# Attention units in pairs in an eight-core decoder layer: two scores matmuls, then the values matmuls of the two units before

## The chip, the cores and the metric

The kernel runs on all 8 NeuronCores of one Trainium2 chip. Two cores share one of the four sequences: each computes the attention for all 512 tokens of its sequence and the last part of the layer for its own 256. The time is device microseconds of the slowest core, and the number reported is the median of the runs. Nothing is exchanged between the cores.

## The reference

One decoder layer in fp32, cut to what matters here:

```
x = x + attn(layernorm(x))            # 16 query heads of 32, one shared key/value head, causal mask
x = x + xattn(layernorm(x), w, d)     # two linear layers with int8 quantisation of rows, SiLU gate
x = x + ffn(layernorm(x))             # SiLU MLP of 1376 with routed low-rank parts, top 2 of 8

scores = einsum('bqhd,bkd->bhqk', q, k) * 32 ** -0.5, causal
attn   = softmax(scores); ctx = einsum('bhqk,bkd->bqhd', attn, v)
out    = ctx @ out_w.T + out_b
```

x is 4 x 512 x 512. Products are kept near fp32 precision by splitting each operand into a high and a low part and adding three products.

## The kernel before

The program is written by hand for each engine. One list, ORDER, names every step of the whole layer (line 207); each engine runs through this list and executes, in this order, its own part of each step that it knows (lines 432 to 435). So the list fixes the order on TensorE, VectorE, ScalarE, GpSimd and on SyncE's DMA queue at once, and an engine waits at a step although later steps of its own could go. `attention_steps` (lines 92 to 122) writes its part of the list as a table of pairs of a time in units and a step, and sorts it by that time.

The attention goes over four token tiles qt of 128 queries. These are the steps:

- `max` (qt, u): TensorE computes scores with the queries on the partitions (lines 816 and 819, mask and product), VectorE reduces them to the negative row maximum (line 1110). For qt = 3 each of the 16 heads is one unit of 512 columns.
- `rows` (qt): the maxima are transposed (line 826), copied by ScalarE (633), their low part taken by VectorE (1115), and moved by a DMA into rows of the query operand, whence the next product subtracts them.
- `scores` (qt, u): a unit is four heads and one key tile kt. TensorE computes 128 keys x 512 (line 839, on the diagonal after a mask product, line 837), ScalarE takes the exponential into one of four probs buffers (line 640). There are 4, 8, 12 and 16 units, 40 in all.
- `values` (qt, u): for each of the four heads a product of the 128 x 128 probabilities with the 32 columns of v, and one with a column block of ones for the row sums (line 854). Each writes 32 of the 128 output partitions; an fp32 product runs as two passes, so a unit is 16 matmuls.
- `sums`, `context`, `split_context` (qt, half): after half of a tile's groups VectorE takes the reciprocals (1125 to 1128) and scales (1134), ScalarE copies the high part (646), GpSimd subtracts the low part (572).
- `out` (qt): the output projection, 12 matmuls of 512 columns (lines 767 to 769) into bank 5. The first six need half 0, the last six need half 1.
- `ln2_stats`, `ln2_norm` (qt): VectorE adds and takes the statistics (1139, 1066, 1068), GpSimd the reciprocal deviation (534, 536), VectorE normalises (1072). Then `turn2`, `xmax` and `turned2` transpose the tile (871, into bank 5 as well), take its maxima (1149) and copy it out (660, 662).
- `split_small`: ScalarE copies three small weights (656), GpSimd subtracts (560). `split_wo`, `turn_w`, `wmax_of`, `turned_w` and `turn_d` (line 885), `dmax_of` (1159), `turned_d` (675, 677) prepare weights of later stages.

Banks of PSUM are handed out in rings: `max`, `rows`, `scores`, `turn_w` and `turn_d` take banks 0 to 4 in the order of the list. The context sums have two pairs of accumulators in banks 6 and 7.

Behind the attention comes the quantised product (from `amax` on), whose steps depend on the last tile's ln2 and turn2, and then the feed-forward. These steps are outside the change.

Of the kernel before, what the change touches and what calls it, by code (L numbers as in the profile page):

```python
# [62 lines left out]
SCORES_BEFORE = [sum(len(u) for u in SCORE_UNITS[:qt]) for qt in range(TT + 1)]  # L63
# [28 lines left out]
def attention_steps():  # L92

    units = [(qt, u) for qt in range(TT) for u in range(len(SCORE_UNITS[qt]))]
    maxima = [[("max", qt, u) for u in range(len(MAX_UNITS[qt]))] for qt in range(TT)]
    at = [(-100 + i, step) for i, step in enumerate(maxima[0] + maxima[1])]
    at += [(-99.9, ("split", 0)), (-100 + len(maxima[0]) + 0.5, ("rows", 0)), (-62, ("bias",))]
    early = 5
    at += [(-60 + i, step) for i, step in enumerate(maxima[2][:early])]
    at += [(-58.5, ("rows", 1))]  # L100
    at += [(0.3 + 0.5 * i, step) for i, step in enumerate(maxima[2][early:])]
    at += [(6.8, ("rows", 2))]
    at += [(7.6 + 0.68 * i, step) for i, step in enumerate(maxima[3])]
    at += [(19.6, ("rows", 3))]
    for n, (qt, u) in enumerate(units):
        at += [(n, ("scores", qt, u)), (n + 2.2, ("values", qt, u))]
    for qt in range(TT):
        end = SCORES_BEFORE[qt + 1] + 1.3
        middle = end - 2 * (qt + 1)
        for half, when in enumerate((middle, end)):  # L110
            at += [(when + 0.3, ("sums", qt, half)), (when + 0.3, ("context", qt, half)), (when + 1.8, ("split_context", qt, half))]
        for after, name in ((3.6, "out"), (6.2, "ln2_stats"), (7.6, "ln2_norm"), (8.6, "turn2"), (9.5, "xmax"), (10.3, "turned2")):
            at.append((end + after, (name, qt)))
    at += [(0.5 + i, ("split_wo", i)) for i in range(KT)]
    at += [(10, ("mlp_load",)), (12, ("split_small",))]
    for i in range(TT):
        at += [(26.5 + 2 * i, ("turn_w", i)), (27.7 + 2 * i, ("wmax_of", i)), (28.6 + 2 * i, ("turned_w", i))]
    for i in range(TT // 2):
        at += [(41.3 + 0.1 * i, ("turn_d", 2 * i)), (43.5 + 0.1 * i, ("dmax_of", 2 * i)), (43.6 + 0.1 * i, ("turned_d", 2 * i))]
    at += [(43.8, ("wmax",))]  # L120
    for _, step in sorted(at, key=lambda a: a[0]):
        yield step
# [82 lines left out]


ORDER = [*first_steps(), *attention_steps(), *mlp_steps(), *feed_forward_steps()]
MAX_COUNT = {step[1:]: n + 1 for n, step in enumerate(step for step in ORDER if step[0] == "max")}

# [1241 lines left out]
```

## Time and profile before

| | us |
|---|---|
| median of 3 runs | 256.19 |
| lowest, highest | 254.93, 263.03 |
| span of the profiled execution, slowest core (7) | 254.2 |
| spans of the other cores | 247.6 to 251.2 |
| busy on core 7: TensorE, VectorE, ScalarE, GpSimd | 199.8, 154.5, 110.7, 85.4 |
| chain that ended last: TensorE, VectorE, ScalarE | 48%, 28%, 10% |

The profiled execution has no time of its own apart from its span. The median lies 2.0 us above that span and the lowest run 0.7 us above it. The attention stage runs from about 38 us (the first maxima) to 118 us (the last values matmul). A busy TensorE can still be one that runs at half its clock, so the granted clock is to be read beside it. In the rows of the timeline the duration of a matmul includes its way through the array; what one costs in a stream is the distance between two starts.

### The profile page before, as it was taken

Reading aid. Unit: us, or ns where it says so; the run is one execution under the profiler, and the core shown is the slowest. Engines: PE = TensorE matmul, PEld = TensorE weight load, DVE = VectorE, ACT = ScalarE, POOL = GpSimd, SP = SyncE. Lnnn points to the kernel's source line nnn. Section 1 sums busy time; section 2 is a strip of 40 time slices with the busy share of each in tenths; the row PEclk is TensorE's granted clock in tenths of the full one; section 3 lists DMA queues with packets and bytes.
Section 4 is the critical chain, followed back from the end, with each engine's and each line's share of the span. In section 5 each row is a group of like instructions: output and inputs, shape, how many; then the busy total and the mean of one; then the engine's idle time right before and its main releaser. Section 6 shows DMA issues by size and latency. Waiting matters only on the chain.

```text
span 254.2 us, 4133 instructions; the slowest of 8 cores (247.6 to 254.2 us)
## 1 busy us (share of the span) xinstructions
PE 199.8 (79%) x1608; PEld 155.1 (61%) x1608; DVE 154.5 (61%) x314; ACT 110.7 (44%) x225; POOL 85.4 (34%) x95
## 2 busy tenths in 40 slices
PE   0699949899979989998332843395999998969994
PEld 0577739667646646666222512275899987859982
DVE  2726797984994353443559987877243533676633
ACT  2327994553533267475481515250112314856210
POOL 3760009961161021101179631747000004645200
PEclk9999985999985899999855775557899999998998
DMA  6898220001600000002997000000000049900002
GB/s 155 261 236 278 44 44 3 3 3 38 214 4 0 0 5 3 0 3 71 348 283 234 5 0 0 0 3 0 0 3 0 1 136 372 344 7 0 0 3 83
DMA packets 6503, 20.24 MB, mean 80 GB/s; under 512 B 1388, under 2 KB 2476, under 8 KB 4852
## 3 DMA queue, kind: packets, MB, share of 16 engines
q1 hardware_dynamic: 6340, 19.92, 25.2%
q8 instruction: 13, 0.21, 0.4%
q10 hardware_dynamic: 144, 0.07, 0.1%
q14 instruction: 6, 0.05, 0.1%
HBM read 18.05 MB, written 0.52 MB: 73 GB/s over the span
## 4 chain that ended last, share of the span: by engine, by line
PE 48%; DVE 28%; ACT 10%; DMA 6%; issue 4%; POOL 2%; SPq 1%; DVEq 0%; POOLq 0%; ACTq 0%
PE banks L767 8%; PE banks L854 7%; PE banks L768 7%; PE banks L769 7%; PE banks L839 3%; PE banks L819 3%; DMA wqkv_raw<-wqkv 3%; DMA raw<-ffn 3%; DVE negm L1110 3%; ACT qst L624 3%; PE banks L816 2%; DVE stack L453 2%; DVE xn L1072 2%; PE banks L837 1%; ACT high L706 1%
## 5 line engine op out<-in xcount | busy, mean ns | idle before, releaser
L585 POOL TENSOR_TENSOR low<-raw,high 128x512 fp32r<-128x512 f32 x22 | 30.3, 1402 | 73.4 <-ACT high L706 73.3
L640 ACT ACTIVATE probs<-banks 128x512 f32<-128x512 f32 x40 | 23.7, 598 | 32.8 <-PE banks L839 32.7
L1110 DVE TENSOR_REDUCE negm<-banks 128x1 f32<-128x384 f32 (+3 forms) x44 | 26.2, 637 | 14.3 <-PE banks L819 14.1
L767 PE MATMUL banks<-xT_h,high 128*128 128x256 f32 x88 | 25.3, 288 | 1.4 <-POOL low L585 1.4
L768 PE MATMUL banks<-xT_l,high 128*128 128x256 f32 x88 | 24.9, 283 | 0.0
L769 PE MATMUL banks<-xT_h,low 128*128 128x256 f32 x88 | 24.8, 282 | 0.0
L706 ACT ACTIVATE high<-raw 128x512 fp32r<-128x512 f32 (+1 forms) x33 | 19.0, 640 | 5.6 <-DMA raw<-ffn 5.5
L819 PE MATMUL banks<-kst,qst 97*128 97x128 f32 (+3 forms) x64 | 20.7, 394 | 0.0
L767 PEld LDWEIGHTS banks<-xT_h,high 128*128 128x128 f32 x88 | 16.8, 190 | 2.7 <-issue 2.2
L572 POOL TENSOR_TENSOR hT_l<-cx,hT_h 128x256 fp32r<-128x256 f32 x8 | 5.8, 729 | 37.3 <-ACT hT_h L646 37.3
L854 PE MATMUL banks<-probs,v 128*32 128x128 f32 x320 | 17.5, 291 | 0.7 <-ACT probs L640 0.7
L839 PE MATMUL banks<-qst,kst 99*128 99x512 f32 x40 | 17.9, 449 | 0.0
L816 PE MATMUL banks<-mask_r 128*128 128x128 f32 (+2 forms) x44 | 14.8, 337 | 3.5 <-ACT qst L628 2.6
L768 PEld LDWEIGHTS banks<-xT_l,high 128*128 128x128 f32 x88 | 16.7, 190 | 0.2
L854 PE MATMUL banks<-probs,ones 128*32 128x128 f32 x320 | 16.7, 282 | 0.0
L769 PEld LDWEIGHTS banks<-xT_h,low 128*128 128x128 f32 x88 | 16.7, 190 | 0.0
L1098 DVE SCALAR_TENSOR_TENSOR qst<-banks,bq_sb,qst 32x512 fp32r<-32x512 f32 x16 | 11.9, 746 | 7.1 <-ACT qst L624 6.6
L816 PEld LDWEIGHTS banks<-mask_r 128*128 128x128 f32 x44 | 9.6, 219 | 7.8 <-ACT qst L628 2.7
L854 PEld LDWEIGHTS banks<-probs,v 128*32 128x32 f32 x320 | 6.5, 109 | 12.7 <-issue 9.7
L624 ACT ACTIVATE qst<-banks,bq_sb 32x512 fp32r<-32x512 f32 x16 | 10.9, 681 | 6.9 <-PE banks L769 6.5
L819 PEld LDWEIGHTS banks<-kst,qst 97*128 97x128 f32 x64 | 13.4, 234 | 0.6
L748 ACT ACTIVATE hd_h<-hd 128x256 fp32r<-128x256 f32 x11 | 4.6, 418 | 16.5 <-DVE hd L1332 16.5
(211 smaller groups left out, 501.0 us busy)
## 6 DMA issues: line engine op xcount, KB each, us to landing
raw<-ffn SPq DMA_DIRECT2D x11, 1060.0 KB, 8.9
wqkv_raw<-wqkv SPq DMA_DIRECT2D x4, 288.0 KB, 8.2
x<-x SPq DMA_DIRECT2D x4, 256.0 KB, 4.9
wo_raw<-wo SPq DMA_DIRECT2D x1, 1024.0 KB, 9.1
w_raw<-w SPq DMA_DIRECT2D x1, 1024.0 KB, 8.9
qst<-qst SPq DMA_DIRECT2D x3, 256.0 KB, 2.9
ga_raw<-ga SPq DMA_DIRECT2D x1, 512.0 KB
d_raw<-d SPq DMA_DIRECT2D x1, 512.0 KB, 9.8
```

The costliest lines, as they stand in the source:

```text
L585: pool.tensor_tensor(low[i][:, a:b], raw[i][:, a:b], high[i][:, a:b].bitcast(F32), ALU.subtract).then_inc(lo_ready, 1)
L624: act.activation(qst[0:HD, GROUP * e + j, :], bank("q", e)[rows, :], ACT.Identity, bias=bq_sb[rows, e:e + 1]).then_inc(q_hi, 1)
L640: act.activation(probs[:, (n - 1) % PROBS, :, :], bank("scores", qt, u).rearrange("p (h q) -> p h q", q=P), ACT.Exp, scale=SCALE).then_inc ...
L706: act.activation(high[i][:, a:b], raw[i][:, a:b], ACT.Copy).then_inc(hi_ready, 1)
L767: pe.matmul(to, w_hi, m_hi, start=start, stop=False, skip_group_check=True)
L768: pe.matmul(to, w_hi, m_lo_, start=False, stop=False, skip_group_check=True)
L769: return pe.matmul(to, w_lo, m_hi, start=False, stop=stop, skip_group_check=True)
L816: pe.matmul(diagonal, mask_r[:, 0, :], mask_r[:, 1:2, :].to_broadcast([P, heads, P]), start=True, stop=False, skip_group_check=True)
L819: mm = pe.matmul(ps[:, h * n:(h + 1) * n], qst[0:MROW, GROUP * g + h0 + h, qt * P:(qt + 1) * P], kst[0:MROW, 0:n], start=False, stop=True, ...
L839: pe.matmul(ps, kst[0:MROW + 2, kt * P:(kt + 1) * P], qst[0:MROW + 2, GROUP * g:GROUP * g + GROUP, qt * P:(qt + 1) * P], start=kt != qt, s ...
L854: mm = pe.matmul(to[HD * c:HD * c + HD, at:at + P], weights, probs[:, (n - 1) % PROBS, c, :], start=first and to is av[pair % 2], stop=(kt ...
L1110: dve.tensor_reduce(negm[:, qt, h0:h0 + heads], bank("max", qt, u)[:, 0:heads * n].rearrange("p (h n) -> p h n", n=n), AX.X, ALU.max, nega ...
```

## The change

The times in the table of steps change. Units are taken in pairs: both scores steps of an even unit n and of n + 1 stand at n, both values steps at n + 3.95, and the end of each tile's groups is set 0.68 units later (1.98 in place of 1.3). As the table is sorted, other steps change places with these.

```diff
     for n, (qt, u) in enumerate(units):
-        at += [(n, ("scores", qt, u)), (n + 2.2, ("values", qt, u))]
+        pair = n - n % 2
+        at += [(pair + 0.01 * (n % 2), ("scores", qt, u)), (pair + 3.95 + 0.01 * (n % 2), ("values", qt, u))]
     for qt in range(TT):
-        end = SCORES_BEFORE[qt + 1] + 1.3
+        end = SCORES_BEFORE[qt + 1] + 1.98
```

The line numbers of the changed kernel are higher by one behind the added line.

TensorE, the end of the attention: the last products of scores (L839), values (L854) and the turns of d (L885) before, from S(3,14) on:

```order
L839 MATMUL banks<-qst,kst 128x512
L854 MATMUL banks<-probs,v 32x128 x4
L854 MATMUL banks<-probs,ones 32x128 x4
L839 MATMUL banks<-qst,kst 128x512
L854 MATMUL banks<-probs,v 32x128 x4
L854 MATMUL banks<-probs,ones 32x128 x4
L854 MATMUL banks<-probs,v 32x128 x4
L854 MATMUL banks<-probs,ones 32x128 x4
L854 MATMUL banks<-probs,v 32x128 x4
L854 MATMUL banks<-probs,ones 32x128 x4
L885 MATMUL banks<-cst,d_raw 128x128 x8
```

and now (L840, L855, L886):

```order
L840 MATMUL banks<-qst,kst 128x512 x2
L855 MATMUL banks<-probs,v 32x128 x4
L855 MATMUL banks<-probs,ones 32x128 x4
L855 MATMUL banks<-probs,v 32x128 x4
L855 MATMUL banks<-probs,ones 32x128 x4
L886 MATMUL banks<-cst,d_raw 128x128 x8
L855 MATMUL banks<-probs,v 32x128 x4
L855 MATMUL banks<-probs,ones 32x128 x4
L855 MATMUL banks<-probs,v 32x128 x4
```

Two scores products stand together, then two units of values; the turns of d have moved from behind the last values product to a place between the last two pairs.

GpSimd, from the third copy of a context on (L572), with the reciprocal deviation of tile 0 (L534, L536) and the three subtractions of split_small (L560), before:

```order
L572 TENSOR_TENSOR hT_l<-cx,hT_h 128x2x128 x3
L534 TENSOR_TENSOR veps<-mv,ln_eps 128x1
L536 TENSOR_TENSOR rstd<-veps,half 128x1
L560 TENSOR_TENSOR ga_l<-ga_raw,ga_h 128x1024
L560 TENSOR_TENSOR route_hl<-route_raw,route_hl 128x4x8
L560 TENSOR_TENSOR db_l<-db_raw,db_h 72x512
```

and now:

```order
L573 TENSOR_TENSOR hT_l<-cx,hT_h 128x2x128 x3
L561 TENSOR_TENSOR ga_l<-ga_raw,ga_h 128x1024
L561 TENSOR_TENSOR route_hl<-route_raw,route_hl 128x4x8
L561 TENSOR_TENSOR db_l<-db_raw,db_h 72x512
L535 TENSOR_TENSOR veps<-mv,ln_eps 128x1
L537 TENSOR_TENSOR rstd<-veps,half 128x1
```

The deviation of tile 0 has moved behind the three subtractions.

ScalarE, behind the last exponentials (L640), with the copy of the last context (L646) and the steps turned_d (L675, L677), before:

```order
L640 ACTIVATE probs<-banks 128x512 x4
L646 ACTIVATE hT_h<-cx 128x2x128
L675 ACTIVATE dT<-banks 128x2x128 x2
L677 ACTIVATE d_raw<-d_raw 128x512
L675 ACTIVATE dT<-banks 128x2x128 x2
L677 ACTIVATE d_raw<-d_raw 128x512
```

and now:

```order
L641 ACTIVATE probs<-banks 128x512 x2
L676 ACTIVATE dT<-banks 128x2x128 x2
L678 ACTIVATE d_raw<-d_raw 128x512
L676 ACTIVATE dT<-banks 128x2x128 x2
L678 ACTIVATE d_raw<-d_raw 128x512
L647 ACTIVATE hT_h<-cx 128x2x128
```

The copy of the last context has moved behind both steps turned_d. In the same manner turned2(0) now stands on ScalarE behind the exponentials of units (2,4) and (2,5), where it stood before that of (2,4), and on VectorE the step rows(3) stands ahead of ln2_stats(1), where it stood behind it. SyncE's queue is unchanged.

## Rows read from the trace of the kernel before

**Rows 1.** The page, slices of 6.4 us: VectorE's busy tenths, TensorE's granted clock.

```profile
DVE  2726797984994353443559987877243533676633
PEclk9999985999985899999855775557899999998998
```

**Rows 2.** Windows 75 to 85 us of cores 1 and 7.

```profile
core 1: us, PE busy (x) PEld busy (x) DVE busy (x) ACT busy (x) POOL busy (x), PEclk, DMA share, GB/s
75.00:85.00 10.00, 10.00 (x114) 6.82 (x102) 6.59 (x12) 4.03 (x8) 0.86 (x2) 1.00 0.01 2
...
core 7: us, PE busy (x) PEld busy (x) DVE busy (x) ACT busy (x) POOL busy (x), PEclk, DMA share, GB/s
75.00:85.00 10.00, 10.00 (x53) 6.89 (x53) 3.90 (x6) 2.50 (x5) 0.72 (x1) 0.53 0.00 0
```

**Rows 3.** Timeline of TensorE: start, duration, operation, [idle before].

```profile
69.22 0.45 PE L819 MATMUL banks<-kst,qst 97*128 97x512 f32 x1
69.52 0.40 PE L839 MATMUL banks<-qst,kst 99*128 99x512 f32 x1
69.75 0.22 PE L816 MATMUL banks<-mask_r 128*128 128x128 f32 x1
...
96.01 0.50 PE L839 MATMUL banks<-qst,kst 99*128 99x512 f32 x1
96.44 0.43 PE L854 MATMUL banks<-probs,v 128*32 128x128 f32 x8
...
97.02 0.50 PE L839 MATMUL banks<-qst,kst 99*128 99x512 f32 x1
```

**Rows 4.** Timeline of TensorE, the end of the attention stage.

```profile
115.70 0.43 PE L854 MATMUL banks<-probs,v 128*32 128x128 f32 x8 [0.71 <-ACT probs L640]
...
117.17 0.40 PE L854 MATMUL banks<-probs,v 128*32 128x128 f32 x8
...
117.61 0.40 PE L854 MATMUL banks<-probs,v 128*32 128x128 f32 x8
...
118.16 1.09 PE L885 MATMUL banks<-cst,d_raw 128*128 128x128 f32 x8
...
119.01 0.48 PE L767 MATMUL banks<-wo_h,hT_h 128*128 128x512 f32 x1
```

**Rows 5.** Timelines around turn2(0): TensorE, VectorE, ScalarE, GpSimd.

```profile
67.93 0.39 PE L837 MATMUL banks<-mask_r 128*128 128x512 f32 x1
68.16 0.40 PE L839 MATMUL banks<-qst,kst 99*128 99x512 f32 x1
...
73.00 0.63 PE L871 MATMUL banks<-cst,xn 128*128 128x128 f32 x4 [1.63 <-DVE xn L1072]
...
70.36 2.50 DVE L1072 TENSOR_SCALAR xn<-x,mv,rstd 128x512 f32<-128x512 f32 x1
...
68.59 0.60 ACT L640 ACTIVATE probs<-banks 128x512 f32<-128x512 f32 x1 [0.68 <-PE banks L839]
69.09 1.05 ACT L656 ACTIVATE ga_h<-ga_raw 128x1024 fp32r<-128x1024 f32 x1
...
69.35 0.19 POOL L534 TENSOR_TENSOR veps<-mv,ln_eps 128x1 f32<-128x1 f32 x1 [0.62 <-DVE mv L1068]
...
70.22 2.35 POOL L560 TENSOR_TENSOR ga_l<-ga_raw,ga_h 128x1024 fp32r<-128x1024 f32 x1
...
72.93 1.28 POOL L560 TENSOR_TENSOR db_l<-db_raw,db_h 72x512 fp32r<-72x512 f32 x1
```

**Rows 6.** Timeline behind the last values product: ScalarE and TensorE.

```profile
119.96 0.42 ACT L646 ACTIVATE hT_h<-cx 128x256 fp32r<-128x256 f32 x1 [2.54 <-DVE cx L1134]
...
121.23 0.50 PE L767 MATMUL banks<-wo_h,hT_h 128*128 128x512 f32 x1 [0.58 <-POOL hT_l L572]
...
122.15 0.65 ACT L677 ACTIVATE d_raw<-d_raw 128x512 f32<-128x512 f32 x1
```

**Rows 7.** Timelines around turn2(1): VectorE and TensorE.

```profile
87.91 0.68 DVE L1139 TENSOR_TENSOR x<-banks,x 128x512 f32<-128x512 f32 x1
...
91.71 0.54 DVE L1072 TENSOR_SCALAR xn<-x,mv,rstd 128x512 f32<-128x512 f32 x1
...
92.39 0.63 PE L871 MATMUL banks<-cst,xn 128*128 128x128 f32 x4 [0.83 <-DVE xn L1072]
```

## The prediction

> **What bounds the kernel now.** I began with the clock and busy tenths per slice, [rows 1]. TensorE's granted clock is full in slices 7 to 10 and 14 to 18, in the attention stage, and falls in slices 11 to 13 (70 to 89 us). VectorE shows a 9 in slice 7 (44.5 to 51 us) and an 8 in slice 8: there the row maxima bound the stage. After that VectorE is free for long stretches and TensorE is not, so TensorE's stream is what the stage lasts, plus the places at which it waits. The change has to be judged by three things: what a switch of the array costs, what happens at those waits, and what ScalarE does behind the last unit.
>
> The windows, [rows 2], put a price on the clock: from 75 to 85 us the slowest core, 7, was granted 0.53 and core 1 the full clock, so core 7 lost 4.7 us there (10 x 0.47). Six of the eight cores stood below 0.8 in that window, cores 1 and 4 at 1.00. What TensorE did before the fall was wait: [rows 5] has it idle for 1.63 us before turn2(0) at 73.00.
>
> **Terms.** S is one scores matmul, V the 16 values and sums matmuls of one unit (profile rows of x8 and x8), M one row-maximum unit of the last token tile. All 320 + 320 of the V matmuls, 40 S, 44 M and every product remain; no DMA is added. Only orders change.
>
> **Fewer switches (gain).** In [rows 3] S starts at 96.01, V at 96.44, the next S at 97.02: S takes 0.43 and V 0.58. Away from V, S at 69.52 hands over after 0.23, M (69.22 plus the 0.06 of its mask) takes 0.36. So S pays 0.10 for coming after V and 0.10 for standing before one. In [rows 4] V follows V after 0.44 (117.17 to 117.61), and only the last takes 0.55. One merge of two V therefore gives 0.10 + 0.10 + 0.13 = 0.33 us. V blocks stood alone but for the last three (38 groups); now they are 20, so 18 merges, 5.9 us at most. Five lie ahead of S(2,0), one at V(1,6), four up to turn2(1), eight behind it.
>
> **Up to S(2,0).** Five merges, 1.65 us, but in the first four units VectorE sets the pace: eleven maxima now stand before the first sums where ten stood. I take **-1.4** (ends -0.7, if VectorE eats most of it, and -1.65).
>
> **turn2(0).** On GpSimd the three subtractions of split_small now stand ahead of veps and rstd of ln2_stats(0). Before, turn2(0) began 5.07 us after the mask of S(2,0) (67.93 to 73.00). Now the chain is, all from [rows 5]: mask to ga_h 1.16 (67.93 to 69.09), ga_h 1.05 and 0.08 to GpSimd, ga_l and route 2.71 (70.22 to 72.93), db_l 1.28, veps and rstd 0.87 (69.35 to 70.22), 0.10, the normalisation 0.54 and 0.14 to TensorE ([rows 7]: 91.71 + 0.54 to 92.39). Sum 7.9 us. By then TensorE has S(2,2), S(2,3) with a mask and one M more done (1.2 us), and V(1,6) merged; it arrives after 4.2 us and idles 3.7. Term: 7.9 - 5.1 - 1.2 = **+1.6** (ends 0, where the order moves nothing that TensorE awaits, and +2.5). VectorE stands at the normalisation meanwhile, with the next maxima, sums(1,1) and context(1,1) queued behind it; none of them is needed by TensorE before out(1).
>
> One price here needed a choice. The same normalisation took 2.50 us at 70.36, beside ga_l on GpSimd, and 0.54 at 91.71, with GpSimd idle. In the new order it waits for rstd, which comes after the subtractions, so I take 0.54. The Trainium skill (SBUF — State Buffer, Who interferes with whom) says that a VectorE operation in a two-port mode, tensor_scalar among them, and a GpSimd operation hold the shared port pair exclusively and the loser is fully blocked. By that rule 2.50 is a collision, and it goes; by the price that this very instruction has in the trace the sum would be 2.0 us higher.
>
> **turn2(0) to turn2(1).** Four merges in this stretch with V(2,0) to V(2,7): -1.3, and -0.3 for the one at half speed. Against that, turned2(0) on ScalarE now stands behind the exponentials of S(2,4) and S(2,5), and out(1) needs its bank: two exponentials and two copies against two M, +0.6 (ends 0 and +1.3). And rows(3) now stands ahead of ln2_stats(1) on VectorE and waits for a copy behind the exponentials of S(2,6), S(2,7). From the end of out(1): M, two V, mask, S is 1.8; 0.43 to the exponential ([rows 5]: 68.16 to 68.59), 0.5 and 0.6 for two, 0.3 for the copy, 0.3 for negm_hl, then from the addition to the end of the normalisation 3.7 (4.34 from 87.91 to 92.25, less the 0.6 of rows(3) in it), 0.14: 7.75. TensorE arrives after six V, six S, two masks and M, 5.9, and idles 1.85 where it idled 0.83, [rows 7]: +1.0. Term **0.0**.
>
> **turn2(1) to the last V.** Eight merges, **-2.6**. The wait of 0.71 at 115.70, [rows 4], came from an exponential queued behind turned_w, absx and xnT; the last exponentials now come about a microsecond before their V, since two V and the turns of d stand ahead: **-0.7** (ends 0 and -0.7). Exponentials, copies and absolutes of one pair take ScalarE 2.1 us, TensorE 2.2: just covered, and if it isn't, this 0.7 is what fails.
>
> **Behind the last V.** The turns of d, 0.85 us at 118.16, [rows 4], lay beside VectorE's sums. Now they stand between V(3,13) and V(3,14): with a switch in and out **+1.05**. And split_context(3,1) now stands on ScalarE behind turned_d(0) and turned_d(2). In [rows 6] the copy hT_h began at 119.96; the four operations of turned_d ended at 122.80 (122.15 + 0.65), next start 0.1 earlier. These wait for VectorE's maxima behind context(3,1) and start no sooner, so hT_h comes at 122.7: **+2.75**, with GpSimd's hT_l and six of the twelve matmuls of out(3), which waited for exactly this at 121.23 ([rows 6]), behind it. That chain, ln2, turn2(3), amax, runs alone to the quantisation. TensorE now idles some 3.4 us there, so those six matmuls may run at half the clock: six matmuls of 0.23, up to +1.4, I take **+0.6**.
>
> **Sum:** -1.4 + 1.6 + 0.0 - 2.6 - 0.7 + 1.05 + 2.75 + 0.6 = +1.3 us. The profiled execution's span was 254.2, so 255.5; the median of the runs stands 2.0 above that span, so **257.5** as a time, 0.5% slower than 256.19. The median of a measurement of this kernel tells 2% (5.1 us) from no change, hence this is a forecast of no change. The slowest core decides, and I leave its low-clock stretch after turn2(0) as long as it was.
>
> **Rivals.**
> - *A second fall of the clock* at turn2(1). Place: the 1.85 us of idle there, where 0.83 left the clock alone; the point from which it decides is an idle as long as the 1.63 us that went before the fall on six cores. Price: as [rows 2], 4.7 us; time 262.2, slower by 2.3%. For it: the idle is as long. Against: my 1.85 is a difference of two chains with an error of half a microsecond, and the price is that of the worst core; at two thirds of it the time is 260.6. Chance 0.22.
> - *Waits overlap more than I count.* If turned2(0) and rows(3) cost nothing and turn2(0) is neutral, 1.6 + 0.6 + 1.0 go: 254.3. For it: VectorE's real order at these places shifts with each of its waits. Chance 0.17.
> - *A switch costs only the two times 0.10*, and V after V saves nothing, as [rows 4] shows it at the very end only: 18 x 0.13 = 2.3 less gain, 259.8. Chance 0.08.
> - *The clock stays up in the slow cores too*, as in core 1: -4.7, 252.8, and with the waits overlapping under 251. Against it: TensorE's idle is twice as long as before. Chance 0.08.
> - *Forecast*, 0.45, its own range 255.5 to 259.5.
>
> **Numbers.** The bounds of the single terms give about 2 us either way; the range 253.5 to 261.5 takes in the overlap, the dearer V and the smaller second fall, and leaves out the worst fall and the clock that stays up. Faster by over 2% (under 251.1) needs the fourth case with the second: 0.06. Slower by over 2% (over 261.3) is most of the first rival and some long stretch at low clock in the forecast: 0.17. Within 2%: 0.77.
>
> **What would show it.** V to V 0.44 and about 0.33 less per pair in the timeline; TensorE idle before turn2(0) near 3.7 us with ga_l ahead of rstd on GpSimd, the normalisation at 0.54; idle before turn2(1) near 1.85; no idle at V(3,12); hT_h of the last half 3 us after its context instead of 0.04; the last V about 2 us earlier than 118.2 on a core of the same clock, and the amax later by 1 or 2 us. Wrong it would be if the copy of the last context were not awaited, or if the windows show a second stretch under 0.8 between 90 and 115 us.

## The result, and the profile after

| | before | changed |
|---|---|---|
| median of 20 runs, us | 255.71 | 256.53 |
| lowest, highest | 253.50, 263.03 | 255.67, 266.19 |
| span of the profiled execution, slowest core | 254.2 (core 7) | 254.7 (core 2) |
| spans of the other cores | 247.6 to 251.2 | 248.8 to 254.1 |

The ratio of the changed kernel to the one before is 1.005, with a 95% interval of 1.0027 to 1.0072. This is slower by half a per cent: within 2%, but not nothing. The forecast was 257.5, its range 253.5 to 261.5. In some executions of either kernel the cores of one die run at a lower granted clock and the time is some per cent longer (266.19 is one of these, and so is the profiled execution of e1_tail below); every ratio is taken without them.

The page of the changed kernel, TensorE's granted clock in slices of 6.4 us, counted from 0 as in the prediction:

```profile
PEclk9979976999977999999555685557699999999999
```

The clock still falls behind slice 10, but only slices 11 and 12 show it; the kernel before showed three, [rows 1]. To say where the time went I cut the slowest core of each profile at the same six events on TensorE and VectorE: the first mask of the attention, the mask of S(2,0), turn2(0), turn2(1), the last sums matmuls, and the addition to the last token tile. Three of these rows of the kernel before, core 7, are not among the groups:

```profile
46.84 0.42 PE L837 MATMUL banks<-mask_r 128*128 128x512 f32 x1
...
117.83 0.40 PE L854 MATMUL banks<-probs,ones 128*32 128x128 f32 x8
...
122.98 0.69 DVE L1139 TENSOR_TENSOR x<-banks,x 128x512 f32<-128x512 f32 x1 [0.55 <-PE banks L769]
```

The same events in the timelines of the changed kernel, core 2 (start, duration, operation, [idle before, releaser]):

```profile
46.06 0.43 PE L838 MATMUL banks<-mask_r 128*128 128x512 f32 x1
...
65.41 0.50 PE L838 MATMUL banks<-mask_r 128*128 128x512 f32 x1
...
73.19 1.09 PE L872 MATMUL banks<-cst,xn 128*128 128x128 f32 x4 [3.22 <-DVE xn L1073]
...
91.60 0.63 PE L872 MATMUL banks<-cst,xn 128*128 128x128 f32 x4 [1.42 <-DVE xn L1073]
...
114.31 0.40 PE L855 MATMUL banks<-probs,ones 128*32 128x128 f32 x8
...
123.12 0.69 DVE L1140 TENSOR_TENSOR x<-banks,x 128x512 f32<-128x512 f32 x1 [4.22 <-PE banks L770]
```

| stretch | before | changed | difference | predicted |
|---|---|---|---|---|
| first mask to the mask of S(2,0) | 21.09 | 19.35 | -1.74 | -1.4 |
| to turn2(0) | 5.07 | 7.78 | +2.71 | +2.8 |
| to turn2(1) | 19.39 | 18.41 | -0.98 | -1.2 |
| to the last sums matmuls | 25.44 | 22.71 | -2.73 | -2.25 |
| to the addition | 5.15 | 8.81 | +3.66 | +3.35 |
| sum | 76.14 | 77.06 | +0.92 | +1.3 |

The predicted column regroups the terms: the chain of 7.9 us less the 5.1 us of before is the second row, and the 1.2 us of work that TensorE does ahead of turn2(0) is taken off the third; the turns of d (+1.05) belong to the fourth. The events lie at different distances from the program's start (core 2 began the attention 0.78 us earlier than core 7 had), and behind the addition the changed kernel takes 0.36 us more (131.58 against 131.22), so that the spans differ by 0.5 and not by 0.92.

The same cuts on the other cores show what belongs to the order and what to the clock. The first, second and fourth stretch are equal on all eight cores of a profile to within 0.05 us. The third is not: 14.79 to 19.39 us before, 16.79 to 18.49 now; nor is the last of the changed kernel (8.29 to 9.15, before 5.15 to 5.18). So the table compares a core that lost much to the clock before with one that lost less. The median of the eight cores' spans rose more than the slowest one did: from 249.4 to 252.7 us in the two profiles, and over all the executions that the ratios are taken from it is 251.9 in the changed kernel against 249.5, 250.1 and 250.4 in the kernel before on the three chips of the experiments, 1.5 to 2.4 us more. The slowest core's span rose by only 0.5 to 0.8 in the same executions (254.7 against 253.9 to 254.3).

The time is lost in two places and won back in the others. What bounds the second row and the last is no engine's throughput but a step that an engine must finish in order before another can have its input.

### The profile page after: what moved, and what is told of

It is laid out like the page before. It is cut to its first block, busy times and chain, and to the rows that moved or that the text cites. A ratio compares the mean times of both kernels' runs of the same rounds, so it can differ in the third digit from the quotient of the medians.

```text
span 254.7 us, 4133 instructions; the slowest of 8 cores (248.8 to 254.7 us)
## 1 busy us (share of the span) xinstructions
PE 192.4 (76%) x1608; PEld 155.7 (61%) x1608; DVE 152.0 (60%) x314; ACT 109.2 (43%) x225; POOL 85.2 (33%) x95
## 4 chain that ended last, share of the span: by engine, by line
PE 44%; DVE 27%; ACT 13%; DMA 6%; issue 4%; POOL 3%; SPq 1%; DVEq 0%; POOLq 0%
PE banks L855 7%; PE banks L768 7%; PE banks L769 6%; PE banks L770 6%; DVE stack L454 3%; PE banks L840 3%; DMA wqkv_raw<-wqkv 3%; PE banks L820 3%; DMA raw<-ffn 3%; ACT high L707 3%; ACT qst L625 3%; PE banks L838 2%; DVE negm L1111 2%; PE banks L872 1%; PE banks L817 1%
## 5 line engine op out<-in xcount | busy, mean ns | idle before, releaser
L641 ACT ACTIVATE probs<-banks 128x512 f32<-128x512 f32 x40 | 21.9, 596 | 25.2 <-PE banks L840 25.0
L820 PE MATMUL banks<-kst,qst 97*128 97x128 f32 (+3 forms) x64 | 19.0, 382 | 0.0
L855 PE MATMUL banks<-probs,v 128*32 128x128 f32 x320 | 16.8, 283 | 0.0
L855 PE MATMUL banks<-probs,ones 128*32 128x128 f32 x320 | 16.3, 276 | 0.0
L817 PE MATMUL banks<-mask_r 128*128 128x128 f32 (+2 forms) x44 | 13.2, 300 | 3.5 <-ACT qst L629 2.6
L840 PE MATMUL banks<-qst,kst 99*128 99x512 f32 x40 | 14.1, 418 | 0.0
L535 POOL TENSOR_TENSOR veps<-mv,ln_eps 128x1 f32<-128x1 f32 x10 | 2.3, 231 | 29.3 <-DVE mv L1069 29.3
```

The lines of the kernel that those rows point to most:

```text
L641: act.activation(probs[:, (n - 1) % PROBS, :, :], bank("scores", qt, u).rearrange("p (h q) -> p h q", q=P), ACT.Exp, scale=SCALE).then_inc ...
L817: pe.matmul(diagonal, mask_r[:, 0, :], mask_r[:, 1:2, :].to_broadcast([P, heads, P]), start=True, stop=False, skip_group_check=True)
L820: mm = pe.matmul(ps[:, h * n:(h + 1) * n], qst[0:MROW, GROUP * g + h0 + h, qt * P:(qt + 1) * P], kst[0:MROW, 0:n], start=False, stop=True, ...
L840: pe.matmul(ps, kst[0:MROW + 2, kt * P:(kt + 1) * P], qst[0:MROW + 2, GROUP * g:GROUP * g + GROUP, qt * P:(qt + 1) * P], start=kt != qt, s ...
L855: mm = pe.matmul(to[HD * c:HD * c + HD, at:at + P], weights, probs[:, (n - 1) % PROBS, c, :], start=first and to is av[pair % 2], stop=(kt ...
```

## The experiments

Nine runs of eight kernels, in three groups on three chips; each group has its own runs of the kernel before (medians 255.78, 255.79 and 256.06). My theory: the pairs save 0.33 us for each merged pair of values blocks, and three changes of order pay it back: (a) split_small ahead of the deviation of tile 0, (b) the turns and copies of d ahead of the last context's copy, (c) rows(3) and turned2(0) in the way at out(1) and turn2(1). The rivals were that a switch is worth less than 0.33, and that the clock, not the order, decides.

**e1_tail.** The changed kernel with the turns of d behind the last pair of values, as they were before:

```diff
-        at += [(41.3 + 0.1 * i, ("turn_d", 2 * i)), (43.5 + 0.1 * i, ("dmax_of", 2 * i)), (43.6 + 0.1 * i, ("turned_d", 2 * i))]
-    at += [(43.8, ("wmax",))]
+        at += [(41.98 + 0.1 * i, ("turn_d", 2 * i)), (44.18 + 0.1 * i, ("dmax_of", 2 * i)), (44.28 + 0.1 * i, ("turned_d", 2 * i))]
+    at += [(44.48, ("wmax",))]
```

> The changed kernel with the end of the attention put back: the turns of d behind the last values, and the last split_context ahead of turned_d. My theory (the tail cost is real: 1.05 for the turns, 2.75 for the copy, some half-clock matmuls): 3.8 to 4.4 us less than the changed kernel, ratio to the kernel before 0.987 to 0.991. Rival (the tail is covered by the loads or by the chain behind it): no difference to the changed kernel, 1.005.

Measured: 251.68 us, ratio to the kernel before 0.9832 (0.9800 to 0.9865). Against the 1.005 of the changed kernel this is a gain of 2.2%, 5.6 us, more than I expected; from the two intervals it lies between 4.1 and 7.0. VectorE's last context and ScalarE in the changed kernel, core 2:

```profile
115.98 0.42 DVE L1135 TENSOR_TENSOR cx<-banks,rden 128x256 f32<-128x256 f32 x1
...
117.03 0.66 ACT L676 ACTIVATE dT<-banks 128x256 f32<-128x256 f32 x2 [4.18 <-DVE wtmax L1160]
...
118.62 0.65 ACT L678 ACTIVATE d_raw<-d_raw 128x512 f32<-128x512 f32 x1
119.14 0.43 ACT L647 ACTIVATE hT_h<-cx 128x256 fp32r<-128x256 f32 x1
```

and in this kernel, core 2:

```profile
115.71 0.42 ACT L647 ACTIVATE hT_h<-cx 128x256 fp32r<-128x256 f32 x1 [2.49 <-DVE cx L1135]
```

The context that hT_h copies was begun by VectorE at 115.98 in the changed kernel, so it was there at 116.4; the copy came 2.7 us later, behind turned_d(0) and turned_d(2), which nothing on the path to this addition needed. These are six operations, three to a step (the timeline puts the two copies of a step into one row of x2; the prediction counts rows and calls them four): ScalarE waited for VectorE's maxima until 117.03 and was then busy with them until 119.14. Here it comes as soon as the context is done. From the last sums matmuls (113.56) to the addition (118.73) it is 5.17 us again.

**b2_tail.** The same cause by itself: the kernel before, with only the steps of d moved ahead of the last two units of values.

```diff
-        at += [(41.3 + 0.1 * i, ("turn_d", 2 * i)), (43.5 + 0.1 * i, ("dmax_of", 2 * i)), (43.6 + 0.1 * i, ("turned_d", 2 * i))]
-    at += [(43.8, ("wmax",))]
+        at += [(40.0 + 0.01 * i, ("turn_d", 2 * i)), (42.2 + 0.1 * i, ("dmax_of", 2 * i)), (42.3 + 0.1 * i, ("turned_d", 2 * i))]
+    at += [(42.5, ("wmax",))]
```

> The kernel before, with only the end as in the changed kernel: the turns of d ahead of the last two values, the last split_context behind turned_d. My theory: 3.8 to 4.4 us more, ratio 1.015 to 1.017. Rival (the tail is covered): 1.000.

Measured: 260.68 us, ratio 1.0195 (1.0167 to 1.0222), 5.0 us slower. Its ScalarE and TensorE, core 2:

```profile
123.16 0.43 ACT L646 ACTIVATE hT_h<-cx 128x256 fp32r<-128x256 f32 x1
...
124.45 0.79 PE L767 MATMUL banks<-wo_h,hT_h 128*128 128x512 f32 x1 [4.14 <-POOL hT_l L572]
```

The copy stands behind the operations of turned_d and the projection waits 4.14 us for it, as in the changed kernel. No pairs are needed for this loss. Cut at the same events, this core shows its parts against core 2 of the kernel before: from turn2(1) to the last sums matmuls 26.57 us where it was 25.40 (+1.17, the turns of d between the values), from there to the first of the last six projection matmuls 6.13 where it was 3.41 (+2.72, the copy), and from that one to the addition 3.02 where it was 1.75 (+1.27, these matmuls at the lower clock). Together that is 5.2 where the sum had 1.05 + 2.75 + 0.6 = 4.4; the two experiments' times, 5.6 and 5.0 us, agree with it.

**e2_small.** The changed kernel with split_small somewhat later, behind the deviation of tile 0 on GpSimd:

```diff
-    at += [(10, ("mlp_load",)), (12, ("split_small",))]
+    at += [(10, ("mlp_load",)), (13.7, ("split_small",))]
```

> The changed kernel with split_small moved behind ln2_norm(0), nothing else. My theory: TensorE's idle of 3.2 us before turn2(0) goes, and with it the fall of the clock after it on most cores (2 to 3 us more): 5 us less than the changed kernel, ratio 0.985. Rival (another wait, for the context of the half or for the maxima, takes the idle's place): 0 to 1 us less, ratio 1.001 to 1.005.

Measured: 253.10 us, ratio 0.9898 (0.9866 to 0.9930), 3.9 us less than the changed kernel and short of the 5 expected. The order did what it should, yet TensorE still idled 1.56 us before turn2(0), released by the normalisation. VectorE and GpSimd at that place, slowest core (6):

```profile
69.15 2.42 DVE L1073 TENSOR_SCALAR xn<-x,mv,rstd 128x512 f32<-128x512 f32 x1
...
68.92 2.37 POOL L561 TENSOR_TENSOR ga_l<-ga_raw,ga_h 128x1024 fp32r<-128x1024 f32 x1
```

The subtraction ga_l starts as soon as rstd is out and runs over the same stretch as the normalisation, which then takes 2.42 us and not 0.54. I had got rid of the wait and brought back the collision of the kernel before, [rows 5]. Part of the low clock stayed too: from 70 to 90 us four of the eight cores were granted the full clock, two 0.91 and two 0.83. Not all of that followed this idle: on core 6 the clock fell only at 77 us, after an idle of 1.08 us before out(1).

**b1_small and b1_again.** The same edit in the kernel before, run twice. There the scores matmuls are spaced otherwise, and at 13.7 the subtractions land far enough from the normalisation.

> The kernel before, with only split_small moved behind context(1,1) and ln2_norm(0). My theory: the normalisation takes 0.54 in place of 2.50 us, TensorE's idle of 1.63 us goes, and the low clock behind it in six of eight cores: 3 to 6 us less, ratio 0.977 to 0.988. Rival (the clock falls for another reason): 1.6 us less or nothing, 0.994 to 1.0.

> b1_small once more on the chip of e5_best, as its partner without pairs: both theories 0.975 to 0.981.

Measured: 249.61 us, ratio 0.9775 (0.9739 to 0.9811), and again 250.48 us, 0.9784 (0.9739 to 0.9829). TensorE has no idle before turn2(0), and the granted clock from 70 to 90 us is 1.00 on all eight cores. So 2.2%, 5.5 to 5.8 us, could be had by this one number, without any pairs: close to the price of the stretch of low clock and the 1.63 us of idle in [rows 2, 5], 4.7 + 1.63 = 6.3 on the slowest core.

**e3_waits.** The changed kernel with the two moved steps near out(1) and turn2(1) put back:

```diff
-    at += [(19.6, ("rows", 3))]
+    at += [(20.2, ("rows", 3))]
-            at.append((end + after, (name, qt)))
+            at.append((15.9 if (name, qt) == ("turned2", 0) else end + after, (name, qt)))
```

> The changed kernel with turned2(0) ahead of the exponentials of (2,4) and (2,5), and rows(3) behind ln2_stats(1). My theory: the 1.25 us before out(1) and about 1 of the 1.4 us before turn2(1) go: 1.5 to 2.5 us less than the changed kernel, ratio 0.996 to 0.999. Rival (these waits lie beside VectorE's chain, which keeps its length): no difference, 1.005.

Measured: 255.97 us, ratio 1.0005 (0.9978 to 1.0031), 1.2 us less than the changed kernel, less than expected, and with an interval that still overlaps that of the changed kernel a little. The idle before out(1) was gone, the one before turn2(1) was not. VectorE at that place, slowest core (1):

```profile
88.49 0.28 DVE L1116 TENSOR_TENSOR negm_hl<-banks,negm_hl 16x128 fp32r<-16x128 f32 x1 [2.36 <-ACT negm_hl L634]
...
90.35 0.54 DVE L1073 TENSOR_SCALAR xn<-x,mv,rstd 128x512 f32<-128x512 f32 x1
```

rows(3) now stands behind the statistics, but still ahead of the sums and of the normalisation. The wait of 2.36 us moved with it, and TensorE's idle was 1.57 us where it had been 1.42.

**e6_rows.** The other way out: rows(3) earlier, where its copy is long done, and nothing else.

```diff
-    at += [(19.6, ("rows", 3))]
+    at += [(17.97, ("rows", 3))]
```

> The changed kernel with rows(3) alone moved, to 17.97. My theory: VectorE's copy of the maxima no longer waits behind the exponentials of (2,6) and (2,7), and the 1.42 us of idle before turn2(1) go: 1.2 to 1.5 us less than the changed kernel, ratio 0.999 to 1.000. Rival (the idle is the length of sums, context and normalisation, whatever stands ahead): no difference, 1.005.

Measured: 255.72 us, ratio 0.9997 (0.9966 to 1.0028), 1.35 us less, with about 1 us of uncertainty on this difference as on that of e3_waits. Only the idle of TensorE before turn2(1) went; 3.21 us before turn2(0) and 0.94 us before out(1) stayed.

**e4_all.** The edits of e1_tail, e2_small and e3_waits together.

> The changed kernel with all three put right, so that only the pairs are left. My theory: the gains add, since they lie at different places of one stream: 3.8 to 4.4, 5 and 2 us, ratio 0.955 to 0.965. Rival (pairs save only the switch in and out, 3.6 us in all, and the clock falls anyway): ratio 0.975 to 0.985.

Measured: 248.23 us, ratio 0.9693 (0.9655 to 0.9732), just above the expectation and below the rival's. Two idles of TensorE, core 2, name what was left:

```profile
69.81 0.63 PE L872 MATMUL banks<-cst,xn 128*128 128x128 f32 x4 [1.57 <-DVE xn L1073]
...
84.81 0.63 PE L872 MATMUL banks<-cst,xn 128*128 128x128 f32 x4 [1.57 <-DVE xn L1073]
```

On three of its cores, 4, 6 and 7, the clock fell right behind the second of these idles, at turn2(1), where it had not fallen in the changed kernel. Core 6, the turn and then the granted clock around it:

```profile
88.31 0.63 PE L872 MATMUL banks<-cst,xn 128*128 128x128 f32 x4 [1.58 <-DVE xn L1073]
```

```profile
73.00:88.00 15.00, 12.81 (x165) 9.12 (x165) 10.03 (x22) 5.08 (x11) 3.00 (x5) 1.00 0.01 2
88.00:94.00 6.00, 5.69 (x75) 4.03 (x76) 1.37 (x4) 3.37 (x8) 0.73 (x1) 0.72 0.01 3
94.00:110.00 16.00, 16.00 (x248) 11.71 (x250) 7.65 (x16) 12.02 (x25) 2.22 (x4) 1.00 0.01 2
```

The columns of a window's row are the window, its length, the busy time of TensorE, its weight loads, VectorE, ScalarE and GpSimd, then the granted clock, the DMA share and GB/s. From turn2(1) to the last sums matmuls these three cores took 23.1 us, the other five 21.6.

**e5_best.** e4_all with both misses mended: split_small far behind the normalisation, rows(3) early.

```diff
-    at += [(20.2, ("rows", 3))]
+    at += [(17.97, ("rows", 3))]
-    at += [(10, ("mlp_load",)), (13.7, ("split_small",))]
+    at += [(10, ("mlp_load",)), (17, ("split_small",))]
```

> The pairs with the end and turned2(0) put right as in e4_all, but split_small at 17 (behind turn2(0), not only behind ln2_norm(0)) and rows(3) at 17.97 (between the values of (2,3) and the scores of (2,6)). In e4_all TensorE still idled 1.57 before turn2(0), 0.62 before out(1), 1.57 before turn2(1). My theory: these 3.8 us are the rest of the pairs' gain, they go but for some tenths: ratio 0.953 to 0.958, about 5 us less than b1_again. Rival (18 merges give 0.2 each, the rest of my 0.33 is pipeline that a stream has anyway): ratio 0.964 to 0.969, 2 to 3 us less than b1_again.

Measured: 243.93 us, ratio 0.9541 (0.9502 to 0.9579). This is the fastest version, 4.6% below the kernel before. Its slowest core (3) around turn2(0), VectorE and TensorE, and then the window of its core 0:

```profile
70.41 0.54 DVE L1073 TENSOR_SCALAR xn<-x,mv,rstd 128x512 f32<-128x512 f32 x1
...
71.27 0.60 PE L872 MATMUL banks<-cst,xn 128*128 128x128 f32 x4
...
75.56 0.50 PE L768 MATMUL banks<-wo_h,hT_h 128*128 128x512 f32 x1 [0.62 <-ACT xnT L663]
```

```profile
70.00:90.00 20.00, 19.27 (x280) 14.04 (x280) 13.36 (x29) 12.27 (x25) 6.08 (x8) 1.00 0.01 3
```

The granted clock is 1.00 in this window, and so on every core. The normalisation takes 0.54 us, and turn2(0) follows with no idle.

What the pairs are worth shows against b1_again, which ran on the same chip and has the same full clock from 70 to 90 us: 243.93 against 250.48, 6.5 us, where about 5 were expected, and 2 to 3 by the rival. It lies in the attention stage. From the first mask to the last addition e5_best takes 63.4 to 63.5 us on all eight cores, b1_again 69.7, 6.3 less; by the stretches of the table above -1.7, +0.8, -1.5, -3.9 and 0. The prediction's own terms, added up afterwards for this comparison, are 18 x 0.33 = 5.9, plus 0.83 and 0.71 for the two idles of [rows 4, 7] that are gone, less 0.62 for the one at out(1): 6.9. A switch worth only two times 0.10 would give 18 x 0.20 + 0.83 + 0.71 - 0.62 = 4.5. The 6.3 of the stage come to 0.30 for each merge.

## Why the prediction was right, and where it was not

**The merge, 0.33 us: right in kind, a little high on the whole.** In the changed kernel the pairs read as follows (TensorE, core 2):

```profile
110.38 0.40 PE L855 MATMUL banks<-probs,v 128*32 128x128 f32 x8
...
110.93 0.73 PE L840 MATMUL banks<-qst,kst 99*128 99x512 f32 x2
111.60 0.43 PE L855 MATMUL banks<-probs,v 128*32 128x128 f32 x8
...
112.06 0.40 PE L855 MATMUL banks<-probs,v 128*32 128x128 f32 x8
```

The scores matmuls follow the second unit of a pair after 0.55, the two of them take 0.67, and in the next pair the second unit follows the first after 0.46. Together that is 1.68 where the single order of [rows 3] takes 2 x (0.43 + 0.58) = 2.02: 0.34 saved. Over all 18 merges it is 0.30 each: the 6.3 us of the stage, the same on every core, lie nearer the 6.9 than the 4.5, so the rival of the cheap switch falls.

**Up to S(2,0), -1.4: -1.74 measured.** VectorE ate nothing of the five merges; the lower end, -1.65, was the better choice.

**turn2(0), +1.6: right in its mechanism.** GpSimd of the changed kernel:

```profile
67.80 2.38 POOL L561 TENSOR_TENSOR ga_l<-ga_raw,ga_h 128x1024 fp32r<-128x1024 f32 x1 [2.32 <-ACT ga_h L657]
...
70.35 1.26 POOL L561 TENSOR_TENSOR db_l<-db_raw,db_h 72x512 fp32r<-72x512 f32 x1
...
71.84 0.55 POOL L537 TENSOR_TENSOR rstd<-veps,half 128x1 f32<-128x1 f32 x1
```

and VectorE behind it:

```profile
72.50 0.55 DVE L1073 TENSOR_SCALAR xn<-x,mv,rstd 128x512 f32<-128x512 f32 x1 [3.76 <-POOL rstd L537]
```

The chain from the mask of S(2,0) to turn2(0) is 7.78 us (7.9 predicted), the idle 3.22 (3.7, as TensorE arrives after 4.6 us and not 4.2), the normalisation 0.55 (0.54). The choice between 0.54 and 2.50 is settled by this and by e2_small: 2.42 us with the subtraction of 2.37 beside it, 0.54 or 0.55 in every run in which the normalisation does not meet this subtraction. By the rule of the Trainium skill that the prediction cited (SBUF — State Buffer, Who interferes with whom), that the loser of the shared port pair is fully blocked, the trace agrees: 2.42 is within 0.1 us of the subtraction's whole length; whether it is the port and not something else no run shows.

**The stretch of low clock: kept at its length, and it was shorter.** This is an assumption of the sum that missed. The windows of the changed kernel's slowest core:

```profile
73.00:77.00 4.00, 3.81 (x41) 3.05 (x41) 3.90 (x10) 0.42 (x1) 0.73 (x1) 0.57 0.01 4
77.00:79.50 2.50, 1.37 (x10) 0.92 (x6) 1.85 (x3) 2.02 (x4) 0.00 (x0) 1.00 0.00 0
79.50:83.50 4.00, 3.87 (x10) 3.05 (x11) 0.00 (x0) 0.07 (x1) 0.00 (x0) 0.57 0.00 0
83.50:90.00 6.50, 6.50 (x111) 4.43 (x109) 3.02 (x7) 2.31 (x5) 0.36 (x2) 1.00 0.01 3
```

There are two falls, one behind the idle of 3.22 us before turn2(0) and one behind the idle of 1.25 us before out(1), where core 7 of the kernel before had one long one; over the 10 us from 75 to 85 us the granted clock is 0.76 where it was 0.53, [rows 2]. From 70 to 90 us it is 0.83 or 0.91 on all eight cores; before, the three levels 0.74, 0.83 and 1.00 stood side by side. With 0.83 against 0.74 of 20 us this is 1.8 us less clock lost on the slowest core. The changed kernel has no core with the clock up all the time, and none as bad as core 7.

**turn2(0) to turn2(1): near by misses that cancel.** -0.98 was measured for -1.2, though 1.8 us of lost clock came back that had not been counted. So the order cost some 2 us more here than the terms. 0.65 of it is the wait at out(1), put at +0.6 and measured at 1.25:

```profile
79.63 0.60 PE L768 MATMUL banks<-wo_h,hT_h 128*128 128x512 f32 x1 [1.25 <-ACT xnT L663]
```

The idle before turn2(1) went the other way, 1.42 for a predicted 1.85. e3_waits and e6_rows took one of the two idles away each, and gained 1.2 and 1.35 us. The largest miss, 1.5 us, is in the matmuls themselves. The prediction takes off 1.6 for four merges and 1.2 for work done ahead of turn2(0). At the full clock on both sides, TensorE's time between the two turns without its idles went from 13.95 us (b1_again, 14.78 less 0.83) to 12.66 (e5_best, 13.28 less 0.62): 1.3, not 2.8. The order says why. Two scores matmuls more now stand ahead of turn2(0), but two more stand ahead of turn2(1) as well, S(2,10) and S(2,11). The kernel before, behind turn2(1), and the changed kernel, ahead of it:

```profile
92.78 0.48 PE L839 MATMUL banks<-qst,kst 99*128 99x512 f32 x1
...
93.76 0.50 PE L839 MATMUL banks<-qst,kst 99*128 99x512 f32 x1
```

```profile
89.44 0.73 PE L840 MATMUL banks<-qst,kst 99*128 99x512 f32 x2
```

Both kernels run 8 scores units and 8 units of values between the turns, and only one M fewer now, about 0.36 us. That leaves some 0.9 for four merges, less than 4 x 0.33; a likely reason, not tested, is that here units M stand between many of the scores and values.

**The second fall of the clock: not at turn2(1), but at out(1).** The rival's place was turn2(1), and there it did not come: the granted clock from 90 to 115 us is 1.00 on all eight cores. The idle there was 1.42 us; in e3_waits it was 1.57 and did no more. But in e4_all, with 1.58, three of eight cores fell there, at a price of 1.5 us each, so such a fall can come there, at a third of the price of 4.7 us that the rival took from core 7. And in the changed kernel itself four cores, 1, 2, 5 and 6, fell a second time behind the 1.25 us before out(1), a place that neither the sum nor the rival had.

**turn2(1) to the last values, -2.25: -2.73 measured.** The wait of 0.71, [rows 4], is gone, as predicted. The two scores matmuls that now stand ahead of turn2(1) are missing here, about 0.5 us, and the turns of d cost 1.17 for the 1.05 predicted (b2_tail); with both the stretch would have been forecast to within 0.2.

**Behind the last unit, 4.4 in all: 5.0 to 5.2 by b2_tail.** The mechanism is as written, and two of its terms were undersized, the turns of d a little and the half clock by more. The last six matmuls of out(3), changed kernel:

```profile
120.43 0.50 PE L768 MATMUL banks<-wo_h,hT_h 128*128 128x512 f32 x1 [4.13 <-POOL hT_l L573]
120.77 0.56 PE L769 MATMUL banks<-wo_l,hT_h 128*128 128x512 f32 x1
121.12 0.63 PE L770 MATMUL banks<-wo_h,hT_l 128*128 128x512 f32 x1
121.55 0.63 PE L768 MATMUL banks<-wo_h,hT_h 128*128 128x512 f32 x1
```

and the window over them:

```profile
120.00:125.00 5.00, 2.60 (x6) 1.55 (x6) 1.57 (x3) 0.00 (x0) 0.54 (x2) 0.58 0.05 22
```

The idle was 4.13 us where I reckoned 3.4, since the turns of d, which took 0.85 us of this gap in the kernel before, no longer stand in it; the clock of the window is 0.58. From one matmul to the next it is 0.34 to 0.35 at first and then 0.43, against 0.23 to 0.24 where the clock was up (the same six in the kernel before, from the second on). The addition comes 2.69 us after the first of them (120.43 to 123.12) where it came 1.75 after in [rows 6] (121.23 to 122.98): +0.94, with ends 0 and +1.4 given and 0.6 chosen. On cores where all six run at the lower level it is +1.27 (cores 0, 4 and 7). The rest of the 3.66 us is the copy: 2.72 for 2.75.

**The sum.** Named steps that missed: the choice of -1.4, the length of the low clock, the wait at out(1), the credit of 1.2 and the four merges beside it, the half clock. Measured less predicted they are -0.3, -1.8, +0.65, +1.5 and +0.3; with -0.4 at turn2(1), -0.5 up to the last values, -0.1 at turn2(0) and 0.3 without a name the sum is -0.4, as in the table. They nearly cancel, so that the total was right partly by luck: on a core that had kept its clock before, such as core 1, the stage became 4 to 5.5 us longer (71.5 against 75.7 to 77.1). What carried the forecast was that the four places at which the order costs time were found, and the idles and the delay there costed from rows to within 0.75 us each.

## What to carry to other kernels

A reordering that saves switches on TensorE is to be read on the other queues first: here the pairs were worth 6.3 to 6.5 us, and all of it was lost again, most of it where GpSimd, ScalarE or VectorE, in their fixed order, had another step ahead of the one that TensorE waited for. In a kernel whose order is one list, look after each change of spacing at the few small operations that end a serial chain (a deviation, a copy, a normalisation) and at what now stands ahead of them or runs beside them on another engine; changes at four places of the table of times turned a loss of 0.5% into a gain of 4.6%, of which 2.2% were to be had without the pairs. A mended place can leave the next cause behind it, as the collision in e2_small and the wait in e3_waits did, so the idle rows are to be read again after each mend. And where the slowest core decides, look at the others too: here a shorter stretch of low clock on one core hid what the order cost all of them.

## What the runs showed of the hardware

- The same idle of TensorE did not have the same consequence on all cores. Before turn2(0) it was 1.63 us in the kernel before on every core; cores 1 and 4 kept the full clock from 70 to 90 us while six cores fell to 0.83 or 0.74. Before turn2(1) it was 1.57 or 1.58 us in e3_waits and in e4_all; no core fell behind it in e3_waits, three of eight did in e4_all. The idle of 1.25 us before out(1) in the changed kernel was followed by a fall on four of the seven cores that had it.
- A longer idle did not mean a longer stretch at the lower level: with 3.22 us the granted clock from 70 to 90 us was never under 0.83, with 1.63 us it was 0.74 on two cores.
- Where no idle stood before turn2(0) (b1_small, b1_again, e5_best), all eight cores of all three profiles were granted 1.00 from 70 to 90 us, although TensorE idled 0.61 or 0.62 us before out(1) in e5_best and 0.83 us before turn2(1) in the other two.
- One and the same normalisation on VectorE (tensor_scalar, 128x512, fp32) took 0.54 us, and 2.42 to 2.50 us beside a GpSimd subtraction of 128x1024 that took 2.35 to 2.37.
